# FFN tiles with one wide Silu and one wide product, gates and ups as two TensorE groups

**Trace summary.** How to read it: one execution, slowest core, us unless ns; L and a number is a source line. 1 busy time by engine, 2 the same in 40 slices (tenths; PEclk the granted TensorE clock), 3 DMA queues, 4 the chain that set the end, 5 groups by cost and what they waited for, 6 DMA issues and landing times.

```text
span 114.3 us, 3133 instructions
## 1 busy us (share of the span) xinstructions
PE 85.3 (75%) x1247; PEld 50.6 (44%) x1247; DVE 79.4 (69%) x201; ACT 61.3 (54%) x113; POOL 73.6 (64%) x123
## 2 busy tenths in 40 slices
PE   5969879699999999939700006996809798996980
PEld 2428637237866677625100003342303665655660
DVE  0078798483487958675540197889999779899950
ACT  0414879766676825500490034864806779979910
POOL 8810069970019589959999878286986466778740
PEclk9999999999999999996785555569996799999998
DMA  2999991387100000000000000000000000101134
GB/s 50 326 320 383 413 356 55 112 232 263 20 7 9 0 6 3 6 6 0 0 0 0 0 0 0 0 0 0 0 3 0 0 6 0 46 0 46 46 96 139
DMA packets 6642, 8.42 MB, mean 74 GB/s; under 512 B 1484, under 2 KB 5324, under 8 KB 6628
## 3 DMA queue, kind: packets, MB, share of 16 engines
q1 hardware_dynamic: 6016, 7.80, 20.1%
q10 hardware_dynamic: 612, 0.42, 1.5%
HBM read 6.97 MB, written 1.25 MB: 72 GB/s over the span
## 4 chain that ended last, share of the span: by engine, by line
POOL 29%; PE 26%; DVE 20%; DMA 11%; issue 6%; ACT 4%; SPq 2%; POOLq 0%; ACTq 0%; DVEq 0%
POOL vs L343 7%; DMA xs<-x 7%; PE bank L1141 7%; PE bank L983 4%; PE bank L1040 4%; DVE kbd L886 3%; DVE fs L899 3%; POOL x L368 3%; PE bank L1004 3%; PE bank L1126 3%; POOL hw L361 2%; PE bank L993 2%; DMA gd<-gparts 2%; POOL w3q L347 2%; POOL w2q L347 2%
## 5 line engine op out<-in xcount | busy, mean ns | idle before, releaser
L927 PE MATMUL bank<-warm 128*128 128x512 bf16 x67 | 20.0, 450 | 1.2 <-DVE warm L630 1.2
L816 DVE TENSOR_TENSOR C<-bank,D 128x512 f32<-128x512 f32 x16 | 10.3, 686 | 8.0 <-PE bank L983 5.8
L1141 PE MATMUL bank<-w1q,xqT 128*128 128x512 bf16 x32 | 11.2, 437 | 6.0 <-DVE kbd L886 4.3
L528 ACT ACTIVATE D<-bank 128x512 f32<-128x512 f32 x16 | 9.4, 596 | 8.1 <-PE bank L1004 7.8
L602 ACT ACTIVATE sq<-kbd 128x1024 f32<-128x1024 f32 x8 | 8.4, 1056 | 7.9 <-DVE kbd L886 7.9
L927 PEld LDWEIGHTS bank<-warm 128*128 128x128 bf16 x67 | 7.3, 113 | 10.9 <-issue 5.3
L886 DVE TENSOR_TENSOR kbd<-bank,D 128x512 f32<-128x512 f32 x16 | 10.5, 686 | 2.4 <-ACT D L588 2.2
L299 POOL TENSOR_TENSOR vbd<-vs,vsum 64x256 f32<-64x256 f32 x8 | 5.9, 762 | 8.9 <-DVE vsum L659 8.9
L588 ACT ACTIVATE D<-bank,ts 128x512 f32<-128x512 f32 x16 | 10.3, 679 | 1.5 <-PE bank L1141 1.4
L1141 PE MATMUL bank<-w2q,xqT 128*128 128x512 bf16 x32 | 11.1, 434 | 0.0
L1057 PE MATMUL bank<-id,xq 128*128 128x128 f16 x16 | 2.1, 312 | 12.0 <-POOL xq L386 12.0
(11 more groups left out here) (132 smaller groups left out, 189.6 us busy)
## 6 DMA issues: line engine op xcount, KB each, us to landing
xs<-x SPq DMA_DIRECT2D x2, 512.0 KB, 6.4
kT<-ctxT SPq DMA_DIRECT2D x2, 512.0 KB, 7.7
vs<-vpair SPq DMA_DIRECT2D x2, 512.0 KB, 6.9
w1f<-w1T SPq DMA_DIRECT2D x1, 1024.0 KB, 11.7
w2f<-w2T SPq DMA_DIRECT2D x1, 1024.0 KB, 13.3
w3f<-w3T SPq DMA_DIRECT2D x1, 1024.0 KB, 7.8
out<-C SPq DMA_DIRECT2D x8, 128.0 KB, 1.8
gd<-gparts SPq DMA_DIRECT2D x2, 96.0 KB, 4.0
```

The source lines that it names most:

```text
L528: a.activation(D[:, c % 3, :], bank[c % 2][:, :], ACT.Exp).then_inc(s["D_ready"], 1)
L816: v.tensor_tensor(C[:, c % 2, :], bank[2 + c % 2][:, :], D[:, c % 3, :], ALU.mult).then_inc(s["C_ready"], 1)
L927: mm(bank[b][:, :], warm[:, 0:P], warm[:, :], start=True, stop=True)
L1141: last = mm(bank[2 * f + n][:, :], xqT[:, i, j * P:(j + 1) * P], w[:, j, f * 512:(f + 1) * 512], start=(j == 0), stop=(j == JE - 1))
```

**Timings so far.**

- median of 3 runs: 115.99 us (114.58 to 117.27)
- profiled execution: 116.07 us, its span 114.3 us
- TensorE, VectorE, ScalarE, GpSimd busy, of the span: 75%, 69%, 54%, 64%
- busy from 75.5 to 85.5 us: TensorE, VectorE, ScalarE, GpSimd: 5.83, 9.66, 4.82, 7.91 us; granted clock 0.97
- busy from 85.5 to 93.3 us: 7.08, 6.41, 5.60, 3.97 us; granted clock 0.78
- busy from 98.5 to 103.0 us: 4.43, 3.91, 3.65, 3.43 us; granted clock 1.00
- Silu, 128x512, x16 (L588): 679 ns each
- product, 128x512, x16 (L886): 686 ns each
- Square, 128x1024, x8 (L602): 1056 ns each
- quantising copy on ScalarE, 128x1024, x1 (L608): 1133 ns
- VectorE product of 128x1024 in the attention stage (L751): 1.22 us

**Computes.**

```python
def bitlinear(x, w):              # activations to 8 bits per row, weights to -1, 0, 1
    xn = rmsnorm(x)
    xq, wq = activation_quant(xn), weight_quant(w)
    return jnp.einsum('bsi,oi->bso', xq, wq)

x = x + xattn(layernorm(x), ctx, ctx, Wi, bi, Wf, bf, ln_scale)   # mLSTM, 16 heads of 16
z = layernorm(x)                                                   # x: (16, 64, 256)
h = silu(bitlinear(z, w1)) * bitlinear(z, w2)                      # w1, w2: (1024, 256)
x = x + bitlinear(h, w3)                                           # w3: (256, 1024)
```

**Change tried.** A tile's gates (1024 columns) now lie in one tensor over two neighbouring PSUM banks, its ups in another. Silu and the product are one instruction each. TensorE issues the gates of tile `i`, then the transposes and the down projection of older tiles, then the ups of tile `i`; the gates wait for the Silu of the tile before, the ups for its product. `sil` has one buffer of 1024 columns.

```diff
-        bank = [ctx.enter_context(nc.psum_tensor(f"bank{i}", [P, 512], F32)) for i in range(8)]
+        wide = [ctx.enter_context(nc.psum_tensor(f"wide{i}", [P, 1024], F32)) for i in range(2)]
+        bank = [wide[i // 2][:, i % 2 * 512:(i % 2 + 1) * 512] for i in range(4)]
+        bank += [ctx.enter_context(nc.psum_tensor(f"bank{i}", [P, 512], F32)) for i in range(4, 8)]
...
-        sil = D
+        sil = D[:, 0:2, :].rearrange("p a b -> p (a b)")
...
                     act.wait_ge(s["c_ready"], i // HALF + 1)
-                    for f in range(2):
-                        act.wait_ge(s["up_done"], 2 * i + f + 1)
-                        a.activation(sil[:, f, :], bank[2 * f][:, :], ACT.Silu, scale=ts[:, 7, i:i + 1]
-                                     ).then_inc(s["sil_ready"], 1)
+                    act.wait_ge(s["gate_done"], i + 1)
+                    if i:
+                        act.wait_ge(s["h_ready"], i)
+                    a.activation(sil, wide[0][:, :], ACT.Silu, scale=ts[:, 7, i:i + 1]).then_inc(s["sil_ready"], 1)
...
-                    for f in range(2):
-                        dve.wait_ge(s["sil_ready"], 2 * i + f + 1)
-                        v.tensor_tensor(hb[:, i % 4, f * 512:(f + 1) * 512], bank[2 * f + 1][:, :], sil[:, f, :],
-                                        ALU.mult).then_inc(s["h_ready"], 1)
+                    dve.wait_ge(s["sil_ready"], i + 1)
+                    dve.wait_ge(s["up_done"], i + 1)
+                    v.tensor_tensor(hb[:, i % 4, :], wide[1][:, :], sil, ALU.mult).then_inc(s["h_ready"], 1)
...
+            def up(i, n):
+
+                for f in range(2):
+                    for j in range(JE):
+                        last = mm(bank[2 * n + f][:, :], xqT[:, i, j * P:(j + 1) * P],
+                                  (w1q, w2q)[n][:, j, f * 512:(f + 1) * 512], start=(j == 0), stop=(j == JE - 1))
+                return last
+
             for i in range(TILES):
                 if i % HALF == 0:
                     pe.wait_ge(s[f"xqT{i // HALF}_ready"], 1)
-                for f in range(2):
-                    if i == 0:
-                        pe.wait_ge(s["C_ready"], CHUNKS)
-                        pe.wait_ge(s["wq_ready"], 2)
-                    else:
-                        pe.wait_ge(s["h_ready"], 2 * (i - 1) + f + 1)
-                    for n, w in enumerate((w1q, w2q)):
-                        for j in range(JE):
-                            last = mm(bank[2 * f + n][:, :], xqT[:, i, j * P:(j + 1) * P],
-                                      w[:, j, f * 512:(f + 1) * 512], start=(j == 0), stop=(j == JE - 1))
-                    last.then_inc(s["up_done"], 1)
-                if i < HALF - 1:
-                    pe.wait_ge(s["h_evac"], 2 * VBANKS)
-                    keep_warm(4, 6)
+                if i == 0:
+                    pe.wait_ge(s["C_ready"], CHUNKS)
+                    pe.wait_ge(s["wq_ready"], 2)
+                else:
+                    pe.wait_ge(s["sil_ready"], i)
+                up(i, 0).then_inc(s["gate_done"], 1)
                 if i == HALF - 1:
                     transpose_x(1)
                 transpose_h(i - TLAG)
                 down(i - LAG)
+                if i:
+                    pe.wait_ge(s["h_ready"], i)
+                up(i, 1).then_inc(s["up_done"], 1)
+                if i < HALF - 1:
+                    pe.wait_ge(s["h_evac"], 2 * VBANKS)
+                    keep_warm(4, 6)
```

More of the change, by code:

```diff
@@ L195, in build @@
             wabs_ready wsum_laid wall_ready wmean_ready wscale_ready wq_laid wq_ready
-            up_done sil_ready h_ready am_ready ss_ready rn_ready qs_ready hq_ready hT_ready
+            gate_done up_done sil_ready h_ready am_ready ss_ready rn_ready qs_ready hq_ready hT_ready
             hqT_even hqT_odd down_done os_ready o_scaled out_ready act_hq_ready last_hq_ready last_ready""".split()
@@ L598, in _ @@
                 if i < TILES:
-                    act.wait_ge(s["h_ready"], 2 * i + 2)
+                    act.wait_ge(s["h_ready"], i + 1)
                     if i:
@@ L897, in _ @@
                 if i < TILES:
-                    dve.wait_ge(s["h_ready"], 2 * i + 2)
+                    dve.wait_ge(s["h_ready"], i + 1)
                     link(v.tensor_reduce(fs[:, 4, i:i + 1], hb[:, i % 4, :], X, ALU.max, apply_absolute_value=True))
@@ L1150, in _ @@
                 down(i - LAG)
-            pe.wait_ge(s["h_ready"], 2 * TILES)
+                if i:
[4 more added lines that the diff above has]
+                    keep_warm(4, 6)
+            pe.wait_ge(s["h_ready"], TILES)
             transpose_h(TILES - 3)
```

**After the run.** New time over old: 1.084, so slower.

The changed kernel took 125.2 us (median of 4 runs, 124.06 to 127.78) beside 115.5 us for the kernel before in the same comparison: ratio 1.084, 95% interval 1.067 to 1.100. It is slower by about 9.7 us. Some executions of a kernel are over 1.5% slower than its fastest, and the ratios leave these out, so a ratio need not be the quotient of the medians beside it. The profiled run shown here took 127.78 us and has a span of 126.0 us; it is the slowest of the four, 2.6 us above the median. Of the 11.7 us by which its span exceeds the one before, 1.0 lies behind the product of tile 7: between VectorE's last instruction and the end there are 3.7 us instead of 2.7, with the last stores.

A forecast was written before the change was run, and what follows sets the result against it. First tiles stay bound by VectorE, later ones by the Silu-product ring and TensorE's new waits; tiles 3 to 7 add 1.3 + 1.4 + 2 + 0.3 + 2, or 7 us, giving 123.0 us, range 119.0 to 126.5.

The forecast's parts named there:

- main mechanism: FFN loop, TensorE: ups behind an older tile's down projection make VectorE's late hqT copy gate the next product, 5.5 for 3.5 us.
- Steps to tiles 5 and 7: Product to product: 3.5 us to copied hqT, 0.9 projection, 1.1 four products and release; 4 us lost in all.
- Tiles 3 and 4: Tile 3's ups behind xq transposes at low clock, 1.3 us later; tile 4's behind a transpose and projection, about 1.4 us.
- The stretch behind the last product: The kernel's tail after the last tile, claimed to be unchanged.
- Wide instructions: Ring of ScalarE and VectorE: product waits for whole Silu, 1.13 us for 0.68, saves 0.07; some 0.3 us a tile longer.
- The way to a time that is not slower: Rival: hqT already copied, TensorE the true limit, early gates fill its gaps; 115.5 us; within 2% 0.04, faster 0.02.

**Why the prediction was right, and where it fell short.**

The forecast was 123.0 us within 119.0 to 126.5, and slower. Measured were 125.2 us against 115.5. Direction and main mechanism held; the time was 2.2 us above the forecast, the loss 9.7 us where 7 had been added up.

**Main cause.** TensorE does its work in program order, and the change puts the transposes and the down projection of older tiles ahead of the ups of the current tile. In turns 5 and 7 (the passes of the loop over tiles for tiles 5 and 7) that projection waits for VectorE's copy of the transposed tile, which VectorE makes last in its turn; so the next product hangs on the end of VectorE's previous turn. With the ups put straight behind the gates, and the wide instructions kept, the kernel took 117.62 us: 7.6 of the 9.7 us are the order, together with the low clock that comes with its waits (the ratio to the kernel before fell from 1.084 to 1.019). With the order kept and Silu and product in halves it took 124.65 us (122.14 in its fastest run), and the long steps stayed. With the order kept and only the copy moved ahead of the product it took 120.44 us: 4.8 us are the wait for that copy.

**Steps to tiles 5 and 7.** The prediction added up copy, projection and four products to 5.5 us from one product to the next. Measured were 5.62 us at tile 5, and 5.62 at tile 7 once TensorE's idle stretches were filled. In the changed kernel the step to tile 7 was 7.19 us: behind 1.88 us of idling the granted clock was 0.53, the projection took 1.76 us for 1.05, the ups 1.91 for 1.03. The prediction counted that stretch at full clock and so was 1.7 us short there.

**Tiles 3 and 4.** Losses of 1.3 us at tile 3 and 1.4 us at tile 4 were forecast, for ups that stand behind the transposes of the inputs of tiles 4 to 7 in tile 3's turn, and behind a transpose and a projection in tile 4's. The ends of the products (start plus length) against before give 1.54 us and 2.79 us. At tile 4 the low clock was missing from the sum: at 0.52 the projection and the ups took 1.92 and 1.77 us. With the idle stretches filled, and so at full clock, the same differences were none at tile 3 and 1.1 us at tile 4: the loss at tile 3 needs the low clock, which the prediction had put in, and the one at tile 4 is that of the order with the low clock on top. So the step that failed is the size of two terms: the low clock was taken into account in turn 3 and left out in turns 4 and 7, although the change itself lengthens the idle stretches ahead of them, from 0.60 to 1.98 us and from 0.55 to 1.88.

The terms side by side, in us, after the difference of 0.24 that was already there at the end of tile 2's product:

| product of tile | forecast | profiled run (127.78 us) |
|---|---|---|
| 3 | 1.3 | 1.54 |
| 4 | 1.4 | 2.79 |
| 5 | 2 | 2.12 |
| 6 | 0.3 | 0.34 |
| 7 | 2 | 3.67 |

The measured column is one execution, 2.6 us above the median; which of its terms are smaller in a median run is not shown. The stretch behind the last product, held unchanged by the prediction, was 1.0 us longer in it; with TensorE's idle stretches filled it was only 0.1 us longer than before, so this is not shown to be a cost of the change.

With the idle stretches of TensorE filled by 34 products of zeros the kernel took 121.59 us, 3.6 less than without; between the two profiled executions the steps to tiles 3, 4 and 7 were 4.8 us shorter. At half clock TensorE starts a product of 512 columns every 0.43 us, at full clock every 0.22. The Trainium skill, "TensorE: Matmul & The Clock Gate", section "Wait — 56ns, not 53.3ns?", gives start-to-start distances of 426.7 ns at 1.2 GHz and 215.7 ns at 2.4 GHz for 512 columns; the trace agrees.

**Wide instructions.** Forecast were 0.3 us a tile more, since the product waits for the whole Silu. That held: 3.86 us between products for 3.52, at every step that is bounded by the ring alone (Silu, product, Square, the copy of the output, next Silu). One wide Silu takes 1.10 us, one wide product 1.22 us. Two halves had taken 1.25 and 1.29 us in all, but overlapped each other, the first product running beside the second Silu. The change saves 0.07 us of VectorE's time a tile and gives up that overlap. The Trainium skill, "VectorE: DVE Perf Modes", section "The TRN2 errata — SBUF-src ops pay a fixed extra latency per instruction", gives (N + 151)/0.96 ns for an fp32 tensor_tensor add; carried over to this product that is an estimate of 691 ns for 512 and 1224 ns for 1024 columns, and the trace has 686 and 1221 on average. Taken one by one, two halves would thus cost 150 ns more than a whole; back to back, only half of that was seen (1.29 us for 1.22).

**The way to a time that is not slower** was said to be that the projections find their operand copied and the gates fill TensorE's gaps. The run with the copy made early is that case at tiles 5 and 7: the long steps vanish, but the time is bounded below by the ring at 3.86 us, not by TensorE. With ring steps of 3.86 us for 3.52 it could not get under the time before at these tiles.

**What to carry to other kernels.**

When two groups of an in-order engine are moved apart, ask for each thing that now stands between them what it waits for: here a projection that had waited for its operand before too (0.42 and 0.55 us), but with no product of the current tile behind it, now holds back that product, through a copy that another engine makes last. Add to every new wait of TensorE the clock at which it comes back. Joining two short instructions saves little (0.07 us here) if the halves were what let two engines overlap: with the saving counted, the step grew by 0.34 us here.

**What was not expected.**

The clock fell after quite short idle stretches, but not after each. In the changed kernel TensorE idled 2.40 us before 101.06 us and then ran its projection in 1.05 us; it idled 1.88 us before 110.55 us and then took 1.76 us. The two stretches look alike in this one engine's rows, and which of them is followed by the low clock differs between runs: with the ups straight behind the gates, the gates of tile 4 took 1.89 us after 1.70 us of idling, while in the changed kernel they took 1.04 us after 1.98 us and the projection behind them 1.92 us. Why one idle stretch is followed by it and another is not stays open. It also means that work which delivers nothing can pay: the 34 products of zeros brought 3.6 us.
